# Projections issued in steps, the context transposed once and kept in DRAM, biases of the output projection added on GpSimd

### What is the reference?

```python
def _L0_xattn_ref(hidden_states, audio_kv, audio_attention_mask, Wq, Wk, Wv, Wo, ln_gamma, ln_beta, gate):
    a = _layer_norm(audio_kv, ln_gamma, ln_beta)
    Q = (hidden_states @ Wq.T) ...
    K = (a @ Wk.T) ...
    V = (a @ Wv.T) ...
    attn = softmax(where(mask, Q K^T * scale, -inf))
    return hidden_states + tanh(gate) * ((attn @ V) @ Wo.T)

def _L1_xattn_ref(hidden_states, encoder_hidden_states, ...):
    x = layer_norm(hidden_states, ln1_w, ln1_b)
    q = (x @ q_w + q_b) ...
    k = (encoder_hidden_states @ k_w + k_b) ...
    v = (encoder_hidden_states @ v_w + v_b) ...
    hidden = (softmax(masked q k^T * scale) @ v) @ cproj_w + cproj_b + hidden_states
    y = gelu(layer_norm(hidden, ln2_w, ln2_b) @ fc_w + fc_b)
    return hidden + y @ proj_w + proj_b
```

### Which lines change?

K, V, Q and FC pieces of attending blocks are issued in two steps in consecutive units, PJ in three; MX pieces and all schedules move. The context of a batch is transposed once, before normalisation, and stored to DRAM as it is; GpSimd scales the turned copy by the rows' inverse deviation for the first layer (the mean is subtracted from wk and wv once, piece C), and the second layer loads the turned copy back. A K or Q piece is copied whole, in fp32, from PSUM to SBUF by ScalarE; GpSimd casts the first bf16 part, and VectorE makes the second from SBUF one unit later. The bias of the output projection leaves TensorE: GpSimd adds it to the residual. The second layer's scale and shift are applied as the turned rows leave PSUM.

```diff
-PREP0_AT = {3: ("T", 0), 6: ("T", 1), 8: ("T", 2), 10: ("T", 3), 11: ("T", 4), 12: ("K", 0, 0), 14: ("T", 5),
-            15: ("K", 0, 1), 16: ("T", 6), 17: ("K", 0, 2), 18: ("XT",), 20: ("K", 0, 3), 23: ("Q",),
-            25: ("K", 1, 0), 27: ("K", 1, 1), 31: ("V", 0), 33: ("K", 1, 2), 36: ("K", 1, 3), 38: ("V", 1),
-            40: ("V", 2), 43: ("V", 3), 45: ("V", 4), 49: ("V", 5), 51: ("V", 6)}
-PREP1_AT = {1: ("T", 0), 2: ("T", 1), 3: ("T", 2), 4: ("T", 3), 6: ("T", 4), 8: ("T", 5), 11: ("T", 6),
-            14: ("K", 0, 0), 16: ("K", 0, 1), 18: ("K", 0, 2), 19: ("XT",), 20: ("K", 0, 3), 23: ("Q",),
-            25: ("K", 1, 0), 28: ("K", 1, 1), 30: ("K", 1, 2), 33: ("K", 1, 3), 36: ("V", 0), 38: ("V", 1),
...
+STEPS = {"K": 2, "V": 2, "Q": 2, "FC": 2, "PJ": 3}
+SHORT = (("K", 0, 3), ("K", 1, 3), ("V", 6))
...
+AT = {
+    0: {5: ("C",), 16: ("XT",), 19: ("Q",),
+        **tiles_at("T", 0, 1, 2, 3, 4, 6, 8), **k_at(11, 13, 15, 17, 21, 24, 27, 29),
+        **tiles_at("V", 31, 34, 37, 40, 43, 46, 47)},
...
+    2: {5: ("WO", 0), 7: ("WO", 1), 16: ("XT",), 19: ("Q",),
+        **tiles_at("T", 0, 1, 2, 3, 4, 6, 8), **k_at(11, 13, 15, 17, 21, 24, 27, 29),
+        **tiles_at("V", 31, 34, 37, 40, 43, 46, 47)},
+    3: {4: ("XT",), 5: ("WO", 0), 6: ("WO", 1), 10: ("HT",), 15: ("Q",), **k_at(1, 3, 8, 13, 17, 21, 28, 29),
+        **tiles_at("FC", 12, 19, 26, 33), **tiles_at("V", 24, 31, 37, 39, 47, 50, 34), **tiles_at("PJ", 42, 45)},
+    14: {5: ("WO", 0), 7: ("WO", 1), 15: ("XT",), 20: ("Q",), **k_at(11, 13, 17, 18, 24, 26, 28, 29),
+         **tiles_at("V", 31, 34, 37, 40, 43, 46, 47)},
...
+}
...
-CTX_LOAD_AT = (43, 15)
+CTX_LOAD_AT = 15
+TURNED_LOAD_AT = 26
...
 FIRST = ([("XT",)] + [("T", k) for k in range(7)] + [("K", 0, c) for c in range(4)]
-         + [("Q",), ("K", 1, 0), ("K", 1, 1), ("K", 1, 2), ("K", 1, 3), ("MX", NG)])
+         + [("Q",), ("K", 1, 0), ("K", 1, 1), ("K", 1, 2), ("S",), ("K", 1, 3), ("MX", NG)])
 
 FIRST_VALUES_AFTER = ("Q",)
 
-FIRST_CHUNKS = {("K", 1, 2): range(3), ("K", 1, 3): range(3, 7), ("MX", NG): range(7, 16)}
+FIRST_CHUNKS = {("K", 1, 0): range(2), ("K", 1, 1): range(2, 4), ("K", 1, 2): range(4, 6), ("S",): range(6, 8),
+                ("K", 1, 3): range(8, 10), ("MX", NG): range(10, 16)}
...
+        self.steps = {}
+        for u, p in self.at.items():
+            n = STEPS.get(p[0], 1) if self.attends and p not in SHORT else 1
+            for k in range(n):
+                assert u - n + 1 + k not in self.steps
+                self.steps[u - n + 1 + k] = (p, k, n)
...
+            def store_turned(blk, k):
+
+                js, cs = turned_part(k)
+                hold(sp, misc_saved, blk.misc(("T", NT // 2)) + 1)
+                sp.dma_start(scr_ctxt[blk.prep_b][:, js, :, cs], ctxt[:, js, :, cs]).then_inc(turned_out, 16)
+
+            def load_turned(blk, blk_b, k):
+
+                js, cs = turned_part(k)
+                if k == 0 and blk.n0 == 2:
+                    hold(sp, turned_out, 16 * (CTX_PARTS + 1) * blk.prep_b)
+                    hold(sp, ctx_scaled, 7 * blk.prep_b)
+                if k == 0 and blk.n0 == 14:
+                    hold(sp, misc_ready, blk.misc0)
+                sp.dma_start(ctxt[:, js, :, cs], scr_ctxt[blk_b][:, js, :, cs]).then_inc(turned_in, 16)
...
+            def spread_rstd(b):
+
+                hold(sp, rstd_out, 32 * b)
+                sp.dma_start(rstd_bc, scr_rstd.unsqueeze(0).broadcast_to([P, S])).then_inc(rstd_in, 16)
...
-        def ctx_apply(engine, blk, js):
-
-            if js[0] == 0:
-                hold(engine, ctx_rstd, blk.prep_b + 1)
-            for j in js:
-                engine.tensor_scalar(ctxn[:, j, :], ctxn[:, j, :], mv[:, j, 0:1], rstd[:, j:j + 1],
-                                     ALU.subtract, ALU.mult).then_inc(ctx_normed, 1)
...
             def split_low(blk, piece):
                 o = split_no(piece)
                 s, (ps, left) = blk.split(o), split_space(blk, o)
                 w = chunk_cols(piece[2]) if piece[0] == "K" else 512
+                if blk.attends:
+                    pool.wait_ge(misc_saved, blk.misc(piece) + 1)
+                    pool.wait_ge(parts_out[blk.split_buffer(o)], 16 * blk.split_uses(o))
+                    pool.tensor_copy(ps[:, 0, 0:w], left[:, 0:w]).then_inc(high_ready, 1)
                 pool.wait_ge(mid_ready, s + 1)
                 pool.tensor_tensor(ps[:, 2, 0:w], left[:, 0:w], ps[:, 1, 0:w], ALU.subtract
                                    ).then_inc(low_ready, 1)
...
+            def scale_turned(blk, k):
+
+                if k == 0:
+                    pool.wait_ge(rstd_in, 16 * blk.prep_b)
+                pool.wait_ge(misc_saved, blk.misc(("T", k)) + 1)
+                js = slice(2 * k, min(2 * k + 2, NT))
+                nj, w = js.stop - js.start, P if k < NT // 2 else LAST
+                pool.tensor_tensor(ctxs[:, js, :, 0:w], ctxt[:, js, :, 0:w],
+                                   rstd_bc[:, P * js.start:P * js.start + w * nj].rearrange(
+                                       "p (j s) -> p j s", j=nj).unsqueeze(2).broadcast_to([P, nj, CH, w]),
+                                   ALU.mult).then_inc(ctx_scaled, 1)
+
+            def bias_x(blk):
+
+                pool.wait_ge(misc_ready, blk.misc(("XT",)) + 1)
+                xs = xin[1 - blk.par]
+                pool.tensor_tensor(xs[:, :, :], xs[:, :, :],
+                                   out_bias[:, 0, :].unsqueeze(1).broadcast_to([P, TT, D]), ALU.add
+                                   ).then_inc(x_biased, 1)
...
+                elif kind in ("K", "Q") and blk.attends:
+                    o = split_no(piece)
+                    _, left = split_space(blk, o)
+                    act.wait_ge(low_ready, blk.split(o) - 1)
+                    if kind == "K":
+                        w = chunk_cols(piece[2])
+                        ins = act.activation(left[:, 0:w], res[:, 0:w], ACT.Identity,
+                                             bias=kbias[blk.prep][:, piece[1]:piece[1] + 1])
+                    else:
+                        for c in range(CH):
+                            ins = act.activation(left[:, T * c:T * c + T], res[:, T * c:T * c + T], ACT.Identity,
+                                                 bias=qbias[blk.prep][:, c:c + 1])
+                    ins.then_inc(misc_saved, 1)
...
+                elif kind == "C":
+                    dve.wait_ge(misc_ready, m + 1)
+                    for k, w in enumerate((wk[0], wv[0])):
+                        for c in range(CH):
+                            ins = dve.tensor_tensor(w[:, c, :], w[:, c, :], res[:, D * k:D * k + D], ALU.subtract)
+                    ins.then_inc(misc_saved, 1)
+                elif kind in ("K", "Q") and blk.attends:
+                    o = split_no(piece)
+                    s, (ps, left) = blk.split(o), split_space(blk, o)
+                    w = chunk_cols(piece[2]) if kind == "K" else 512
+                    dve.wait_ge(high_ready, s + 1)
+                    dve.tensor_tensor(left[:, 0:w], left[:, 0:w], ps[:, 0, 0:w], ALU.subtract).then_inc(rest_ready, 1)
+                    dve.wait_ge(rest_ready, s - 8)
+                    dve.tensor_copy(ps[:, 1, 0:w], left[:, 0:w]).then_inc(mid_ready, 1)
...
-            def shift_rows(res):
-
                 pe.wait_ge(vb_moved, 16 * 5)
                 pe.wait_ge(w_saved, 5)
                 for l in range(2):
                     for g in range(NG):
-                        ins = mm(res[0:1, D * l:D * l + D], vb_pad[l][:, g:g + 1], wo[l][:, g, :],
-                                 start=(g == 0), stop=(g == NG - 1))
+                        ins = mm(res[:, D * l:D * l + D], vb_pad[l][:, g:g + 1].broadcast_to([P, P]),
+                                 wo[l][:, g, :], start=(g == 0), stop=(g == NG - 1))
                 return ins
...
-            def do_piece(blk, piece):
+            def do_piece(blk, piece, step=0, steps=1):
+
+
                 kind, m, res = piece[0], blk.misc(piece), bank(blk, piece)
                 before = m - blk.outstanding(piece)
-                if blk.n0 >= 0 or before:
+                if step == 0 and (blk.n0 >= 0 or before):
                     pe.wait_ge(misc_saved, before)
+                halves = range(2) if steps == 1 else [step]
                 if kind == "T":
                     k = piece[1]
                     js = range(2 * k, min(2 * k + 2, NT))
-                    if blk.prep == 0:
-                        pe.wait_ge(ctx_normed, NT * blk.prep_b + js[-1] + 1)
+                    if blk.n0 < 0:
+                        pe.wait_ge(ctx_normed, js[-1] + 1)
                     elif k == 0:
-                        pe.wait_ge(ctx_in, 16 * (CTX_PARTS + 1) * (blk.n + 2))
+                        pe.wait_ge(ctx_in, 16 * (CTX_PARTS + 1) * {0: 2, 1: 3, 2: blk.prep_b + 2}[blk.n0])
...
                 elif kind == "K":
                     mo, ck = piece[1:]
```

(129 more changed lines are left out.)

194 lines of the change are left out of this document (106 added, 88 removed), and 4 rows, old and new, of tables (PREP0_FIRST_AT, PREP1_AT).

### What did one profiled run look like?

One profiled execution on the slowest core, in us unless ns is written; L12 is line 12 of the kernel. 1 busy time (PEld: TensorE's weight loads), 2 busy tenths in 40 slices (PEclk: granted clock), 3 DMA queues, 4 the chain that ended last, 5 costly groups with the idle time before them and its releaser, 6 DMA issues.

```text
span 1904.0 us, 82610 instructions
## 1 busy us (share of the span) xinstructions
PE 1791.4 (94%) x37060; PEld 1159.8 (61%) x37060; DVE 1321.4 (69%) x2293; ACT 1247.9 (66%) x2271; POOL 466.3 (24%) x505
## 2 busy tenths in 40 slices
PE   6789999999999999999899998999999999999996
PEld 5346656665766657666576665766566655766653
DVE  4677777767677776777667677676767767677752
ACT  3157767676577765777667676677666766576783
POOL 3041014104241043311432024310334104211030
PEclk8699999999999999999999999999999999999998
DMA  7615353353314343253432534235242353314200
GB/s 192 152 42 129 89 140 73 84 138 96 101 50 110 102 118 79 65 127 86 114 97 63 128 91 115 67 84 138 73 119 51 87 128 97 100 42 115 65 3 12
DMA packets 149814, 179.10 MB, mean 94 GB/s; under 512 B 35924, under 2 KB 113789, under 8 KB 149461
## 3 DMA queue, kind: packets, MB, share of 16 engines
q1 hardware_dynamic: 147125, 170.73, 34.4%
q10 hardware_dynamic: 2144, 2.90, 0.6%
q0 software_dynamic: 192, 0.20, 0.1%
HBM read 125.33 MB, written 48.16 MB: 91 GB/s over the span
## 4 chain that ended last, share of the span: by engine, by line
PE 74%; DVE 12%; ACT 4%; DMA 3%; POOL 2%; issue 2%; SPq 2%; ACTq 0%; POOLq 0%
PE p_misc L1209 24%; PE p_mx L1209 15%; PE p_sc L1209 15%; PE p_acc L1262 15%; DVE maxes L939 6%; PE p_misc L1283 3%; DVE rest L1027 2%; ACT parts L781 2%; DMA scr_max<-max_rows 2%; DVE parts L1038 1%; ACT z L814 1%; DMA scr_k<-parts 1%; POOL ctxn L637 1%; DVE st L981 1%; PE p_mx L1199 1%
## 5 line engine op out<-in xcount | busy, mean ns | idle before, releaser
L939 DVE TENSOR_REDUCE maxes<-p_mx 128x1 f32<-128x802 f32 x1024 | 983.3, 984 | 276.0 <-PE p_mx L1209 272.3
L836 ACT ACTIVATE prob<-p_sc 128x512 f32<-128x512 f32 (+1 forms) x1664 | 961.1, 598 | 236.7 <-PE p_sc L1209 214.8
L1209 PE MATMUL p_sc<-qst,kst 100*32 100x256 bf16 x13056 | 710.4, 274 | 11.0 <-DMA qst<-scr_max 7.0
L1209 PE MATMUL p_mx<-kst,qst 97*32 97x401 bf16 x8192 | 582.0, 341 | 26.6 <-DVE maxes L939 25.2
L1209 PEld LDWEIGHTS p_sc<-qst,kst 100*32 100x32 bf16 x13056 | 404.7, 97 | 274.6 <-ACT prob L836 70.1
L1262 PE MATMUL p_acc<-prob,vals 128*17 128x256 f32 x6656 | 544.0, 382 | 0.3 <-ACT prob L836 0.3
L1209 PEld LDWEIGHTS p_mx<-kst,qst 97*32 97x32 bf16 x8192 | 241.1, 96 | 63.2 <-DVE maxes L939 54.1
L670 POOL TENSOR_TENSOR parts<-rest,parts 128x512 bf16<-128x512 f32 (+1 forms) x141 | 137.6, 976 | 550.6 <-DVE parts L1038 550.6
L1262 PEld LDWEIGHTS p_acc<-prob,vals 128*17 128x17 f32 x6656 | 197.3, 97 | 107.0 <-issue 65.0
L1209 PE MATMUL p_misc<-ctxt,wk 128*32 128x512 f32 (+1 forms) x1952 | 190.9, 502 | 8.4 <-ACT z L814 7.3
L1209 PE MATMUL p_misc<-wv,ctxt 128*32 128x256 f32 (+1 forms) x3060 | 192.3, 379 | 0.0
(11 more groups left out here) (161 smaller groups left out, 1099.9 us busy)
## 6 DMA issues: line engine op xcount, KB each, us to landing
kst<-scr_k SPq DMA_DIRECT2D x384, 200.1 KB
scr_k<-parts SPq DMA_DIRECT2D x95, 384.0 KB, 3.2
ctxn<-in_ctx_dram SPq DMA_DIRECT2D x64, 384.0 KB
qst<-scr_q SPq DMA_DIRECT2D x378, 32.0 KB, 2.9
scr_q<-parts SPq DMA_DIRECT2D x15, 384.0 KB, 2.9
xin<-in_x_dram SPq DMA_DIRECT2D x8, 256.0 KB, 2.8
out_dram<-y SPq DMA_DIRECT2D x8, 256.0 KB, 2.0
scr_k<-parts SPq DMA_DIRECT2D x31, 48.8 KB, 2.5
```

The costliest lines, as they stand in the source:

```text
L836: act.activation(prob[0:rows, u % 2, 2 * half:2 * half + 2, :].rearrange("p h t -> p (h t)"), p_sc[0:rows, half, :], ACT.Exp).then_inc(exp ...
L939: dve.tensor_reduce(maxes[:, c:c + 1], p_mx[:, c % 2, :, 0:CW], AX.XY, ALU.max).then_inc(chunk_done, 1)
L1209: ins = mm(into[r0:r1, :], weights[:, r0:r1], moving, start=start, stop=stop)
```

### How fast was the old version?

| what | value |
|---|---|
| time, median of 3 runs (lowest to highest) | 1915.98 us (1906.23 to 1916.17) |
| the profiled execution's own time, its span | 1905.82 us, 1904.0 us |
| busy: TensorE, VectorE, ScalarE, GpSimd | 1791.4, 1321.4, 1247.9, 466.3 us |
| TensorE busy from 50 to 100 us, granted clock | 38.86 us, 0.66 |
| TensorE busy from 100 to 150 us, granted clock | 43.36 us, 1.00 |
| TensorE busy from 400 to 650 us, granted clock | 241.92 us, 1.00 |
| share of the chain that ended last: TensorE, VectorE | 74%, 12% |

### What was predicted before the run?

The prediction took TensorE to bound the kernel, busy for 1791 of 1904 us. Its sum was 1916 - 26 - 9 - 18 - 7 + 3 = 1859 us, range 1828 to 1895.

### What happened to the run time?

Run time went down by 1.4%.

The kernel takes 1886.55 us (median of 4 runs, 1878.91 to 1887.63) against 1916.08 us before, a ratio of 0.9861 with a 95% interval of 0.9836 to 0.9886. It is 29.5 us faster; 57 us were forecast.

What follows compares the result with a forecast made beforehand.

Steps and rivals of the forecast that it cites:

- the work removed: TensorE's queue: second layer's transposes gone for seven batches, about 26 us; bias product of 16 output pieces, 9 us.
- the waits closed: TensorE, 200 to 1800 us: waits for VectorE's residue read (16.6 us) and the maxima (15.3 us); 18 us back.
- the charge for what the change adds: GpSimd's added casts and multiplication, split with a unit of slack, turned context's store and reload: 3 us added.
- The first blocks: Block 0 and near the start: transposing the raw tile and scaling behind it returns about 7 us.
- The rival that was named: VectorE waits for GpSimd's cast before each split, next maxima behind: 81 us, time 1962 us; slower, chance 0.05.

### Why the forecast of 1859 us was too low by 28 us

**Main cause.** The kernel measured 1886.5 us where 1859 was forecast. The changed kernel issues the large stores of a unit (a 384 KB K store, or 1.6 MB of turned context) in the SyncE queue right ahead of the 6 KB store of the score maxima, whose round trip through DRAM gates the next group's scores. TensorE's wait for that load grew from 7.0 to 43.3 us. With nothing but the order in the queue altered, the maxima ahead of the large store, the wait fell to 15.1 us and the kernel took 1860.7 us, 25.8 us less. With the maxima also turned and copied ahead of the unit's other work on TensorE and VectorE, as before the change, it took 1853.9 us. That covers the 28 us that were missing. That this kernel lands near 1859 is partly luck: the work removed had been counted too low and the waits closed too high.

**The step that failed** is the charge for what the change adds: 3 us, on the ground that the split has a unit of slack and that the context's store and reload replace the second load. Both halves count work and not place. The maxima move at units 9, 22, 35 and 48. The new schedule makes a piece of keys at unit 21, where the last one before was at unit 20, in some blocks one at unit 8, and in others the last transpose at unit 8 with the new store of the turned context behind it; each of these stores waits for its data and is issued right ahead of the maxima. In place of 3 us it measured about 28 us of waits, plus about 7 us for the maxima's late turn and copy.

**The work removed** was told right in kind and counted too low: 9 us for the bias product and 26 us for the second layer's transposes. The trace has 32 bias products and not 16, and they held TensorE's queue for 18.2 us; so 44.6 us of work went, not 35, and by its own prices the sum should have read 1850 us. This slip hid some 9 us of the error elsewhere. Not all of such work shows in the time: with the bias products and most of the transposes left out of the kernel before, 36.4 us of queue, its busy time fell by 36.0 us and its time by 26.9; about a quarter returned as waits, among them those for the maxima and for VectorE. The changed kernel's busy time fell by 51.1 us; where the 6 us beyond 44.6 come from isn't known.

**The waits closed**, forecast at 18 us: between 200 and 1800 us the wait for the residue (16.6 us) gave way to 3.8 us for ScalarE's copy, and that for the maxima's reduction fell from 15.3 to 9.0. These are the two that were named, and they gave 19 us; 10 us behind the gelu's copies went besides. But others opened. TensorE's idle time of every kind in this stretch was 60.2 us before and 82.9 us after; with the queue's and the engines' orders mended (1853.9 us) it was still 51.7 us, 8.5 us less than before. So as a net gain the 18 us were never seen. Over the whole run the kernel with both orders mended idles as long as the kernel before (111.0 and 112.6 us, the latter in an execution 10 us quicker than the median): nearly all that it gained is TensorE work. Whether the freed bank or the issue in halves closed the two waits wasn't tried separately.

**The first blocks**, forecast to gain 7 us with the start, lost. Block 0 alone gained: from the copy of the first maxima to that at unit 35 took 94.7 us before and 90.4 after. The setup block had lost 8.7 us by then. VectorE's copy of the maxima at unit 35 came at 170.4, 277.1 and 381.1 us in blocks 0, 1 and 2 before, and at 174.8, 284.1 and 397.9 after: 17 us behind by block 2. The largest stall is at the end of block 1, where the maxima's store follows 1601 stores of 4 bytes. The chain of waits of the kernel after, from 300 to 345 us (start, length, what):

```profile
309.91 8.15 DMA scr_max<-max_rows
318.08 1.86 DMA qst<-scr_max
```

TensorE waits 6.57 us there, from 313.5 to 320.1 us. At 315.8 us, 2.3 us into this wait, its granted clock falls to 0.5, the lower of its two levels (1.2 GHz), for 13.7 us; the kernel before had 3.4 us of it in blocks 1 and 2 together. From block 2 on the changed kernel is 34 us faster than before (1425.0 against 1459.2 us from that copy to the last one), and with the queue's order mended 57 us (1401.9).

**The rival that was named**, VectorE standing behind GpSimd's cast for 81 us, hardly happened: the cast takes 0.528 us, and VectorE waited 24.5 us for casts in all. TensorE's wait for reductions went down, not up.

**What stays open**: why the first maxima are copied at 84.4 us and not at 75.7. Making two K pieces before the first chunk again, as before the change, changed nothing (1888.5 us, copy at 86.8 us). Open too is why moving the 4-byte stores of the inverse deviations behind the maxima cost 11.5 us, though it took 11.8 us off TensorE's wait for the maxima.

### What carries over to other kernels?

When a change delays a step by a unit because it has slack, follow its DMA too: where in the queue does its store land, and what short transfer with a deadline now stands behind it? Count the pieces of a kind in the trace before pricing them. A small store whose round trip gates the busiest engine goes to the queue ahead of any large store of the same moment, and the engines' parts of that path (turn, copy) go ahead of bulk work. Before moving a wait on an in-order queue, look at what stands behind the new place: with the 4-byte stores of the inverse deviations put behind the maxima, the maxima came back in 1.3 us in place of 7, SyncE then waited for those stores itself, and the kernel took 1898.1 us, 11.5 us more.

### What did the runs show of the hardware?

A 6 KB store issued behind 1.6 MB on the same queue had its load issued 3.26 us later, and 1.61 us later when it was issued first (unit 9 of block 4). Over the 16 blocks the mean at unit 9 fell from 3.4 to 1.4 us. The Trainium skill ("DMA: Bandwidth & Descriptors", section "Queues, rings and completion order") says that on each DMA engine descriptors are consumed in ring order and that a semaphore's increment lands only after every earlier write of that engine. By that rule a small store can't report, on the engines that it shares with the large one, before what the large one had still to write there, and these two times agree with it.

The completion of 1601 stores of 4 bytes to DRAM came long after their packets. In the kernel with these stores moved, DMA from 540 to 550 us (busy tenths and GB/s, a quarter of a microsecond a column):

```profile
DMA  0005777100090000000000000000000000000000
GB/s 0 16 8 5 7 7 6 1 0 0 0 66 0 0 0 0 0 0 0 0 0 0 0 0 0 0 0 0 0 0 0 0 0 0 0 0 0 0 0 0
```

The packets are through by 542 us (the 66 behind them is one 16 KB packet of another queue), yet SyncE, waiting for their completion, goes on at 550.26 us: 10 us from issue to completion for 6.4 KB, of which 8 us pass with nearly nothing moving. In the changed kernel the maxima's store behind the same stores took 8.15 us at the end of block 1, against 1.3 us at the end of block 2, where nothing was ahead.
